# Constant products on TensorE at five places of the ending of a four-layer graph network

## The chip, the cores and the metric

The kernel runs on one core of a Trainium2 chip (trn2). The metric is the device time of one execution in microseconds. TensorE is written PE here, VectorE DVE, ScalarE ACT, GpSimd POOL and SyncE SP, as the profile does.

## The reference

Sixteen graphs of 512 nodes and 128 features, each with a dense 512 x 512 adjacency, go through four graph layers in float32. After each layer its result is added to the layer's input and normalised over the features:

```python
x = _layernorm(x + _L0_gnn_ref(...))   # silu(rmsnorm((eps*x + adj@x) @ W1 + b1)) @ W2 + b2
x = _layernorm(x + _L1_gnn_ref(...))   # D^-1/2 adj D^-1/2 (x @ W) + b
x = _layernorm(x + _L2_gnn_ref(...))   # the joint network, on rows 0 to 24 only
x = _layernorm(x + _L3_gnn_ref(...))   # softplus(xn @ W_self + (I - A_norm) @ xn @ W_neigh)
```

The joint network (layer 2) takes the first 25 nodes of a graph in five overlapping groups and runs two graph convolutions with ReLU on each group: 128 to 256 features, then 256 back to 128, with the normalised 25 x 25 adjacency of the group in front of each. The five results are added with softmax weights. All other rows pass layer 2 unchanged.

## The kernel before

**Passes.** Graphs are taken in pairs. `pairs_of` unrolls nine passes, t = 0 to 8, on each engine. In pass t the pair t goes through layer 0 and its adjacency is transposed (this part is under `if one`, true for t below 8), and the pair u = t - 1 goes through layers 1, 2 and 3 (under `if two_`, true for t above 0). `softplus` and the last normalisation of pair t - 2 come in pass t as well. In passes 1 to 7 layer 0's products of the new pair stand between the steps of the old pair. The ninth pass, t = 8, is the **ending**: `one` is false, so only the old pair's layers 1, 2 and 3 are left on TensorE, plus the last rows of both remaining pairs on the other engines.

**Order.** The order of the instructions on each engine is written out by hand; each engine works through its own list in order, and semaphores tie the lists together. `pe.wait_ge(x, n)` holds TensorE until semaphore x has reached n; `last.then_inc(x, 1)` raises it when the last product of a step is done. s = 0 or 1 is the graph within its pair.

**TensorE's list in the ending.** The 128 rows with the joints go first. `neighbours1` (L487) multiplies the scaled rows by the adjacency for columns 0 to 127 of both graphs, `project1` (L519) applies layer 1's weight to them, then come the other 384 columns: `neighbours1(0, j, 1)`, the products with the joints' adjacency (L718, `yg_ps`), `project1(0, 1)`, `neighbours1(1, j, 1)`, `project1(1, 1)`. The last of these waits for `yT_sb`, ScalarE's copy of the PSUM bank (ACT L868). Then the joint network: twenty records of 50 columns (L739, `hg_ps`); VectorE adds the bias and takes the maximum with 0 (DVE L1204, L1208, `hg_sb`); twenty more records of 50 columns with the second weights (L762, `vgT_ps`); VectorE copies (L1223, `vgT_sb`); two transposes (L775, `vg_ps`); VectorE copies (L1234, `vg_sb`); the product with the adjacency (L792, `og_ps`); VectorE adds and takes the maximum (L1242, L1246, `og_sb`); the weighted sum over groups (L806, `fused_ps`). `transpose_rest(s)` (L583) transposes the rows 128 to 511 of layer 3's input, in front of L806 for s = 0 and behind it for s = 1. Layer 3 follows: `values_rest` (L602), `neighbours3` (L626), `transpose_joints` (L591), `values_joints` (L611), `self3` (L638).

**The other engines in the ending.** VectorE's order from the joint network on is: hg, the rest of the statistics of the pair before, vgT, vg, `l2_norm_rest(0)` (L1119 three times and L1123, which wait for `rC13_sb`), og, `l2_norm_rest(1)`, the sum for the joints' rows (L1279) with its statistics (L1283, L1288), `l3_values` (L1271), `l2_norm` for the joints' rows (L1119, L1123, which wait for `rC0_sb`), then results of the pair before (L1082) and the end of layer 3 (L1331, L1336). POOL makes the scales by `pow`: a chain for the rest rows that ends in rC (L1485, `rC13_sb`), starting when `mv1_sb` is there, and a chain for the joints' rows (L1466 to L1485, `rC0_sb`), starting at `mv2_sb`. ScalarE copies layer 3's transposed input into xnT (L952, L960).

**Constant products before.** `keep_busy(n, width)` (L445) multiplies `warm`, a tile filled once with 0.5, by its own first 128 columns into bank 7; nobody reads the result. It is called at the very start (three times 512 columns) and once with 256 columns in the first pass.

**Bank 1** holds the rms rows and every second adjacency block in passes with a new pair, and the result of `neighbours3(1)`, which VectorE reads as `tz` (L1331, `tz_sb`).

Of the kernel before, what the change touches and what calls it, by code (L numbers as in the profile page):

```python
# [17 lines left out]
GRAPHS, NODES, D, HID = 16, 512, 128, 512  # L18
P = 128
# [45 lines left out]
def build(nc, x, adj, l0_eps, l0_w1, l0_b1, l0_rms, l0_w2, l0_b2, l1_w, l1_b, l2_w1, l2_b1, l2_w2,  # L65
# [8 lines left out]
    with ctx:  # L74
        def sb(name, shape):
            return ctx.enter_context(nc.sbuf_tensor(name, shape, fp32))

        def sem(name):
            return ctx.enter_context(nc.semaphore(name))
# [30 lines left out]
        warm = sb("warm", [P, NODES])  # L110

        def const(name, rows=P):
            a, w = cols[name]
            return con[0:rows, a:a + w]
# [74 lines left out]
        bank = [ctx.enter_context(nc.psum_tensor(f"bank{i}", [P, 512], fp32)) for i in range(8)]  # L189
# [107 lines left out]
        tz_sb = sem("tz_sb")  # L297
# [140 lines left out]
        def _(pe):  # L438
            mm = nc.tensor.matmul
            tp = nc.tensor.transpose  # L440

            def keep_busy(n, width=NODES):

                for _ in range(n):
                    mm(bank[7][:, 0:width], warm[:, 0:P], warm[:, 0:width], start=True, stop=True)  # L445

            pe.wait_ge(warm_sb, 1)
            keep_busy(3)
            pe.wait_ge(ident_in, 16)

            def body(t, h, q, one, two_):
                u = t - 1
                three = not (isinstance(t, int) and t < 2)
                first = t == 0
                def a(s):
                    return 2 * t + s + 1

                def c(s):
                    return 2 * u + s + 1
# [23 lines left out]
                def neighbours1(s, j, lo=0, hi=NB, done=y_ps):  # L483

                    if j == 0:
                        pe.wait_ge(x1s_sb, c(s))
                    last = mm(bank[3 + s][:, lo * P:hi * P], x1s[r][s][:, j, :], adjT[r][s][:, j, lo * P:hi * P],  # L487
                              start=(j == 0), stop=(j == NB - 1))
                    if j == NB - 1:
                        last.then_inc(done, 1)  # L490
# [23 lines left out]
                def project1(s, lo=0, hi=NB, ready=yT_sb, done=o1_ps, past=0):  # L514

                    pe.wait_ge(ready, c(s) - past)
                    b = bank[7] if s == 0 else bank[5 if one else 2]
                    for i in range(lo, hi):
                        last = mm(b[:, i * P:(i + 1) * P], yT[s][:, i * P:(i + 1) * P], wl1[:, :],  # L519
                                  start=True, stop=True)  # L520
                    last.then_inc(done, 1)

                def hidden(s, k):

                    if k == 0:
                        pe.wait_ge(aggT_sb, a(s))
                        if s == 0 and three:
                            pe.wait_ge(pre_sb, 2 * t - 2)
                        if first and s == 0:
                            pe.wait_ge(w1_in, 32)  # L530
                    if HB * s + k >= 3:
                        pe.wait_ge(hid_sb if first else sq_sb, 8 * t + HB * s + k - 2)
                    elif HB * s + k == 2 and two_:
                        pe.wait_ge(r1_sb, c(0))
                    mm(hidden_bank(s, k)[:, :], w1[:, k * P:(k + 1) * P], aggT[s][:, :],  # L535
                       start=True, stop=True).then_inc(hid_ps, 1)

                def sum_squares(s):

                    pe.wait_ge(sqsum, a(s))  # L540
                    if first and s == 0:
                        pe.wait_ge(ones_sb, 1)
                    if s:
                        pe.wait_ge(ssq_sb, a(0))
                    for i in range(NB):
                        last = mm(bank[4][:, 2 * i:2 * i + 1], sqT[s][:, 0, i * P:(i + 1) * P], ones[:, :],  # L546
                                  start=True, stop=True)
                    last.then_inc(ssq_ps, 1)

                def spread_rms(s):  # L550

                    pe.wait_ge(rms_sb, a(s))
                    if s:
                        pe.wait_ge(norm_sb, 4 * a(0))
                    for i in range(NB):
                        last = tp(bank[1][:, i * P:(i + 1) * P], rms[s][:, i:i + 1].to_broadcast([P, P]), ident)  # L556
                    last.then_inc(rms_ps, 1)

                def project0(s, k):

                    b = bank[7 if s == 0 else 4]
                    pe.wait_ge(silu_sb, 4 * a(s) - 4 + k + 1)
                    if first and s == 0 and k == 0:
                        pe.wait_ge(l0_in, 16 * L0_LOADS)
                        pe.wait_ge(hid_sb, HB + 2)
                    for i in range(NB):
                        last = mm(b[:, i * P:(i + 1) * P], hT[s][:, k, i * P:(i + 1) * P], w2[:, k, :],  # L569
                                  start=(k == 0 and i == 0), stop=(k == HB - 1 and i == NB - 1))  # L570
                    if k == HB - 1:
                        last.then_inc(o0_ps, 1)
# [141 lines left out]
                if two_:  # L714

                    pe.wait_ge(x2_sb, c(1))
                    for s in range(2):
                        last = mm(bank[6][:, s * GI:(s + 1) * GI], x2[s][:, :], ahatA[r][s][:, :],  # L718
                                  start=True, stop=True)
                    last.then_inc(yg_ps, 1)  # L720
                if not one:
                    project1(0, 1)
                    for j in range(NB):
                        neighbours1(1, j, 1)
                    project1(1, 1)
                if one:
                    hidden(1, 0)
# [5 lines left out]
                for k in range(HB2):  # L733
                    if one and k == 1 and not first:
                        sum_squares(0)
                    if two_:
                        for g in range(NG):
                            at = (k * NG + g) * 2 * JOINTS
                            last = mm(bank[5][:, at:at + 2 * JOINTS], gw1[:, g, k * P:(k + 1) * P],  # L739
                                      ygT[:, :, g, :], start=True, stop=True)  # L740
                if two_:
                    last.then_inc(hg_ps, 1)
                if one:

                    pe.wait_ge(bd_sb, t + 1)
                    pe.wait_ge(aggT_sb, a(1))
                    for g in range(2):
                        last = tp(bank[0][0:GI, P * g:P * g + GI], bd[g][0:GI, :], ident[0:GI, 0:GI])
                    last.then_inc(bdT_ps, 1)
                    if first:  # L750
                        spread_rms(0)
                        hidden(1, 3)
                    else:
                        hidden(1, 3)
                        spread_rms(0)
                if two_:

                    pe.wait_ge(hg_sb, u + 1)
                    for g in range(NG):
                        at = g * 2 * JOINTS  # L760
                        for k in range(HB2):
                            last = mm(bank[6][:, at:at + 2 * JOINTS], gw2[:, g, k, :], hg[:, k, g, :],  # L762
                                      start=(k == 0), stop=(k == HB2 - 1))
                    last.then_inc(vgT_ps, 1)
                if one:
                    pe.wait_ge(ahT_sb, t + 1)
                    for g in range(2):
                        last = mm(bank[0][:, P * g:P * g + GI], const("gather", GI), ahatT[q][g][0:GI, :],
                                  start=True, stop=True)
                    last.then_inc(ahA_ps, 1)  # L770
                if two_:

                    pe.wait_ge(vgT_sb, u + 1)
                    for s in range(2):
                        last = tp(bank[5][0:GI, s * D:(s + 1) * D], vgT[:, s, :, :].rearrange("p g i -> p (g i)"), ident)  # L775
                    last.then_inc(vg_ps, 1)
                if first:
                    project0(0, 0)
                    project0(0, 1)
                    sum_squares(1)  # L780
                    project0(0, 2)
                    project0(0, 3)
                    spread_rms(1)
                elif one:
                    project0(0, 0)
                    sum_squares(1)
                    project0(0, 1)
                if two_:

                    pe.wait_ge(vg_sb, u + 1)  # L790
                    for s in range(2):
                        last = mm(bank[6][0:GI, s * D:(s + 1) * D], ahatT[r][s][0:GI, :], vg[0:GI, s, :],  # L792
                                  start=True, stop=True)
                    last.then_inc(og_ps, 1)
                if one and not first:
                    spread_rms(1)
                    project0(0, 2)
                    project0(0, 3)
# [34 lines left out]
            def guard_prev(eng, what, t, k):  # L833
# [3 lines left out]
                eng.wait_ge(what, 2 * t - 4 + k)  # L837

            pairs_of(body)


# [730 lines left out]
```

## Time and profile before

| | us |
|---|---|
| median of three runs | 505.07 |
| lowest and highest of the three | 503.17, 508.43 |
| the profiled execution | 504.54 |
| its span, first to last instruction | 502.7 |
| TensorE busy | 469.6 |
| VectorE busy | 362.9 |
| ScalarE busy | 223.4 |
| POOL busy | 274.8 |
| mean granted clock of TensorE | 0.973 |

Times in the trace count from the first instruction. "Idle before" stands in brackets behind a group, with what ended it. A float32 product stands in the trace as two records, a transpose as one. Matmuls are pipelined, so consecutive records overlap: a record's mean duration is longer than the distance to the next. The clock column is the share of full speed that TensorE was granted, 1.00 for 2.4 GHz and 0.50 for 1.2 GHz.

### The profile page before, as it was taken

To read this page: it belongs to the slowest core of one execution; us is meant where nothing else is said; L and a number is where in the kernel's file an instruction comes from. 1 tells how busy PE (TensorE), PEld (TensorE's weight loads), DVE (VectorE), ACT (ScalarE), POOL (GpSimd) and SP (SyncE) were. 2 spreads that over 40 slices of the span, in tenths; PEclk is the share of its full clock that TensorE was granted. 3 is DMA by queue.
4 is the path that set the end of the run, shared out by engine and by line. 5 is a ranking of instruction groups with operands and counts; after the bars stand their busy time and mean duration, and the time that the engine had idled before them with its cause. 6 is when DMAs were issued, how large, how long until landed. Compare 5 with 4: busy or idle time off the path is not lost.

```text
span 502.7 us, 8215 instructions
## 1 busy us (share of the span) xinstructions
PE 469.6 (93%) x2888; PEld 358.0 (71%) x2888; DVE 362.9 (72%) x1199; ACT 223.4 (44%) x421; POOL 274.8 (55%) x392
## 2 busy tenths in 40 slices
PE   7877899999999999999999999999999999997891
PEld 4455559966689658986689657896489766895791
DVE  2677737885797668976597866976689766976566
ACT  3443375433852456334753447425663337513011
POOL 0364348743794367851795448842777427952522
PEclk9999999999999998999999998999999999999687
DMA  8650002400160001600042001600025001000002
GB/s 255 164 204 1 2 1 77 135 0 1 42 210 2 1 1 42 210 2 2 21 159 74 0 0 43 211 1 0 2 73 179 1 1 37 6 1 2 0 22 63
DMA packets 32751, 28.28 MB, mean 56 GB/s; under 512 B 4041, under 2 KB 24774, under 8 KB 32710
## 3 DMA queue, kind: packets, MB, share of 16 engines
q1 hardware_dynamic: 32710, 27.75, 17.1%
q8 instruction: 23, 0.38, 0.3%
q14 instruction: 18, 0.15, 0.1%
HBM read 23.55 MB, written 4.19 MB: 55 GB/s over the span
## 4 chain that ended last, share of the span: by engine, by line
PE 77%; DVE 15%; issue 3%; DMA 2%; POOL 1%; SPq 1%; ACT 0%; POOLq 0%; DVEq 0%
PE bank L626 11%; PE bank L535 11%; PE bank L502 10%; PE bank L487 9%; PE bank L569 6%; PE bank L480 5%; PE bank L762 4%; PE bank L519 3%; PE bank L638 3%; PE bank L546 3%; PE bank L739 3%; DVE hT L1114 3%; DVE x L1119 2%; PE bank L602 2%; DMA epsc<-L_gnn_epsilon 2%
## 5 line engine op out<-in xcount | busy, mean ns | idle before, releaser
L569 PE MATMUL bank<-w,hT 128*128 128x128 f32 x512 | 65.9, 277 | 3.4 <-ACT hT L935 3.3
L487 PE MATMUL bank<-adjT,x1s 128*128 128x512 f32 (+2 forms) x144 | 61.3, 547 | 3.1 <-DVE x1s L1299 3.1
L569 PEld LDWEIGHTS bank<-w,hT 128*128 128x128 f32 x512 | 60.9, 192 | 4.2 <-ACT hT L935 4.2
L535 PE MATMUL bank<-aggT,w 128*128 128x512 f32 x128 | 63.5, 620 | 0.2
L502 PE MATMUL bank<-adjT,xin 128*128 128x512 f32 x128 | 61.2, 594 | 1.1 <-DMA xin<-x 1.1
L626 PE MATMUL bank<-vs,adjT 128*128 128x128 f32 x512 | 61.5, 276 | 0.0
L935 ACT ACTIVATE hT<-hT,rmsc 128x512 f32<-128x512 f32 x64 | 42.9, 713 | 39.9 <-DVE hT L1114 39.8
L626 PEld LDWEIGHTS bank<-vs,adjT 128*128 128x128 f32 x512 | 59.5, 193 | 0.0
L863 ACT ACTIVATE adjT<-bank 128x512 f32<-128x512 f32 x64 | 37.9, 596 | 39.2 <-PE bank L480 39.2
L888 ACT ACTIVATE hT<-bank,b1c 128x512 f32<-128x512 f32 x56 | 40.5, 722 | 18.9 <-PE bank L535 18.9
L1413 POOL TENSOR_TENSOR vE<-mv,ln_eps 128x8 f32<-128x8 f32 (+1 forms) x8 | 3.8, 470 | 82.4 <-DVE mv L1038 82.4
L1532 POOL TENSOR_TENSOR x1b<-x,bl 128x512 f32<-128x512 f32 x16 | 27.9, 1743 | 35.8 <-DVE x L1294 35.8
L480 PEld LDWEIGHTS bank<-con,adjn_both 128*128 128x128 f32 x256 | 31.0, 141 | 22.9 <-issue 19.8
L1114 DVE TENSOR_TENSOR hT<-hT,bank 128x512 f32<-128x512 f32 x64 | 41.2, 675 | 4.1 <-PE bank L556 4.1
L1014 DVE TENSOR_REDUCE sums<-adjn_both 128x4 f32<-128x2048 f32 x16 | 35.9, 2278 | 8.5 <-DMA adjn_both<-adj 8.5
L890 ACT ACTIVATE sqT<-bank,b1c 128x512 f32<-128x512 f32 x56 | 40.7, 727 | 0.0
L1023 DVE SCALAR_TENSOR_TENSOR r<-bank,scal,x1b 128x128 f32<-128x128 f32 x64 | 18.2, 345 | 27.8 <-PE bank L519 27.8
L480 PE MATMUL bank<-con,adjn_both 128*128 128x128 f32 x256 | 37.9, 273 | 0.4 <-ACT adjT L863 0.4
L535 PEld LDWEIGHTS bank<-aggT,w 128*128 128x128 f32 x128 | 21.8, 194 | 22.8 <-ACT sqT L890 13.6
L1362 POOL TENSOR_TENSOR rs<-mv,half 128x4 f32<-128x4 f32 x32 | 35.0, 1092 | 2.5
L487 PEld LDWEIGHTS bank<-adjT,x1s 128*128 128x128 f32 x144 | 23.5, 191 | 16.1 <-issue 11.0
L878 ACT ACTIVATE vs<-pre 128x512 f32<-128x512 f32 x16 | 10.0, 629 | 53.9 <-DVE pre L1336 53.9
(146 smaller groups left out, 946.2 us busy)
## 6 DMA issues: line engine op xcount, KB each, us to landing
adjn_both<-adj SPq DMA_DIRECT2D x15, 1024.0 KB, 7.9
xin<-x SPq DMA_DIRECT2D x16, 256.0 KB, 7.6
out<-yout SPq DMA_DIRECT2D x16, 256.0 KB, 2.3
adjn_both<-adj SPq DMA_DIRECT2D x2, 512.0 KB, 4.1
gw<-L_gnn_W SPq DMA_DIRECT2D x1, 640.0 KB
gw<-L_gnn_W SPq DMA_DIRECT2D x5, 128.0 KB
w<-L_gnn_W SPq DMA_DIRECT2D x2, 256.0 KB, 6.1
con<-shape_constants SPq DMA_DIRECT2D x1, 268.5 KB, 8.1
```

Source lines behind the costliest of these rows:

```text
L480: last = tp(bank[j % 2][:, i * P:(i + 1) * P], adjn[s][:, i, j * P:(j + 1) * P], ident)
L487: last = mm(bank[3 + s][:, lo * P:hi * P], x1s[r][s][:, j, :], adjT[r][s][:, j, lo * P:hi * P], start=(j == 0), stop=(j == NB - 1))
L502: mm(bank[4 if s == 0 else 0][:, :], xin[q][s][:, j, :], adjT[q][s][:, j, :], start=(j == 0), stop=False)
L535: mm(hidden_bank(s, k)[:, :], w1[:, k * P:(k + 1) * P], aggT[s][:, :], start=True, stop=True).then_inc(hid_ps, 1)
L569: last = mm(b[:, i * P:(i + 1) * P], hT[s][:, k, i * P:(i + 1) * P], w2[:, k, :], start=(k == 0 and i == 0), stop=(k == HB - 1 and i == NB ...
L626: last = mm(bank[s][:, i * P:(i + 1) * P], adjT[r][s][:, j, i * P:(i + 1) * P], vs[s][:, j, :], start=(j == 1 and i == 0), stop=(j == 0 an ...
L863: A(adjT[q][s][:, j, :], bank[j % 2][:, :], ACT.Identity, accum_out=sums[q][:, 1, s, j:j + 1]).then_inc(adjT_sb, 1)
L888: A(hT[s][:, k, :], hidden_bank(s, k)[:, :], ACT.Identity, bias=b1c[:, k:k + 1]).then_inc(hid_sb, 1)
L890: A(sqT[s][:, k, :], hidden_bank(s, k)[:, :], ACT.Square, bias=b1c[:, k:k + 1]).then_inc(sq_sb, 1)
L935: A(hT[s][:, k, :], hT[s][:, k, :], ACT.Silu, scale=rmsc[:, k:k + 1]).then_inc(silu_sb, 1)
L1014: V.tensor_reduce(sums[q][:, 0, s, :], adjn[s][:, :, :], AX.X, ALU.add).then_inc(rowsum_sb, 1)
L1114: V.tensor_tensor(hT[s][:, k, :], hT[s][:, k, :], bank[1][:, :], ALU.mult).then_inc(norm_sb, 1)
```

## The change

`keep_busy` gets the bank as a parameter. Five calls are added, all only in the ending and all into bank 1: 256 columns between `neighbours1(1, j, 1)` and `project1(1, 1)`, with a wait for `tz_sb` of the pass before ahead of it; 512 columns behind L739; 256 behind L762; 256 behind L775; 512 behind L792. Each stands after the semaphore increment of the step before it, so the other engines are told of that step first. Ten matmul records with their weight loads are added; nothing is removed.

```diff
-            def keep_busy(n, width=NODES):
+            def keep_busy(n, width=NODES, at=7):
 
                 for _ in range(n):
-                    mm(bank[7][:, 0:width], warm[:, 0:P], warm[:, 0:width], start=True, stop=True)
+                    mm(bank[at][:, 0:width], warm[:, 0:P], warm[:, 0:width], start=True, stop=True)
@@ -722,6 +722,8 @@
                     for j in range(NB):
                         neighbours1(1, j, 1)
+                    pe.wait_ge(tz_sb, 2 * u)
+                    keep_busy(1, NODES // 2, 1)
                     project1(1, 1)
@@ -740,6 +742,8 @@
                 if two_:
                     last.then_inc(hg_ps, 1)
+                    if not one:
+                        keep_busy(1, NODES, 1)
@@ -762,6 +766,8 @@
                     last.then_inc(vgT_ps, 1)
+                    if not one:
+                        keep_busy(1, NODES // 2, 1)
@@ -774,6 +780,8 @@
                     last.then_inc(vg_ps, 1)
+                    if not one:
+                        keep_busy(1, NODES // 2, 1)
@@ -792,6 +800,8 @@
                     last.then_inc(og_ps, 1)
+                    if not one:
+                        keep_busy(1, NODES, 1)
```

## Rows read from the trace of the kernel before

**Rows 1.** The page: busy times, granted clock in 40 slices, the L502 group.

```profile
PE 469.6 (93%) x2888; PEld 358.0 (71%) x2888; DVE 362.9 (72%) x1199; ACT 223.4 (44%) x421; POOL 274.8 (55%) x392
...
PEclk9999999999999998999999998999999999999687
...
L502 PE MATMUL bank<-adjT,xin 128*128 128x512 f32 x128 | 61.2, 594 | 1.1 <-DMA xin<-x 1.1
```

**Rows 2.** Busy time and clock by stretches: length, engines, PEclk, DMA share, GB/s.

```profile
189.00:192.00 3.00, 3.00 (x27) 2.76 (x26) 2.33 (x9) 3.00 (x6) 1.88 (x3) 1.00 0.08 24
193.00:195.00 2.00, 2.00 (x6) 0.86 (x5) 1.70 (x4) 0.20 (x1) 1.92 (x3) 0.50 0.44 131
452.00:455.00 3.00, 1.67 (x15) 1.48 (x14) 2.86 (x7) 0.28 (x1) 0.90 (x2) 1.00 0.00 0
465.50:468.50 3.00, 2.36 (x22) 2.23 (x20) 2.46 (x11) 0.00 (x0) 0.68 (x2) 1.00 0.00 0
469.00:482.50 13.50, 12.10 (x48) 10.43 (x49) 7.14 (x32) 1.34 (x2) 7.70 (x19) 0.50 0.00 0
```

**Rows 3.** TensorE's instructions in order of time, the ending: start, duration, group.

```profile
464.75 0.94 PE L519 MATMUL bank<-wl,yT 128*128 128x128 f32 x6 [0.58 <-ACT yT L868]
...
469.08 4.51 PE L762 MATMUL bank<-hg,gw 128*128 128x50 f32 x20 [1.23 <-DVE hg L1208]
474.10 0.79 PE L775 MATMUL bank<-con,vgT 128*125 128x128 f32 x2 [0.51 <-DVE vgT L1223]
475.41 1.22 PE L792 MATMUL bank<-vg,ahatT 125*125 125x128 f32 x4 [0.52 <-DVE vg L1234]
...
478.83 0.90 PE L583 MATMUL bank<-con,xh 128*128 128x128 f32 x3
...
482.09 3.08 PE L626 MATMUL bank<-vs,adjT 128*128 128x128 f32 x24
485.00 0.38 PE L591 MATMUL bank<-con,xh 128*128 128x128 f32 x2
485.22 2.84 PE L626 MATMUL bank<-vs,adjT 128*128 128x128 f32 x24
```

**Rows 4.** TensorE's instructions in order of time, the start of the kernel.

```profile
6.60 0.60 PE L445 MATMUL bank<-warm 128*128 128x256 f32 x2
```

**Rows 5.** POOL's instructions in order of time, the ending.

```profile
472.64 1.32 POOL L1485 TENSOR_TENSOR rC<-vC,half 128x6 f32<-128x6 f32 x1
...
479.92 0.20 POOL L1466 TENSOR_TENSOR tB<-mv,ln_eps 128x2 f32<-128x2 f32 x1 [4.70 <-DVE mv L1288]
...
481.95 0.70 POOL L1485 TENSOR_TENSOR rC<-vC,half 128x2 f32<-128x2 f32 x1
```

**Rows 6.** VectorE's instructions in order of time, the ending.

```profile
455.08 0.68 DVE L1331 TENSOR_TENSOR xh<-bank,scal 128x512 f32<-128x512 f32 x1
...
475.27 0.85 DVE L1119 TENSOR_SCALAR x<-r,mv,rAB 128x128 f32<-128x128 f32 x3
...
478.73 0.49 DVE L1279 TENSOR_TENSOR r<-bank,x 128x128 f32<-128x128 f32 x2
...
482.81 0.34 DVE L1119 TENSOR_SCALAR x<-r,mv,rAB 128x128 f32<-128x128 f32 x1
...
483.76 0.29 DVE L1123 TENSOR_TENSOR xh<-x,rC 128x128 f32<-128x128 f32 x1
```

**Rows 7.** ScalarE's instructions in order of time, the ending.

```profile
479.77 0.67 ACT L952 ACTIVATE xnT<-bank,betac,gammac 128x384 f32<-128x384 f32 x1 [1.39 <-PE bank L583]
```

**Rows 8.** Groups of instructions by form, TensorE, 452 to 493 us.

```profile
L762 PE MATMUL bank<-hg,gw 128*128 128x50 f32 x20 | 4.5, 419 | 1.2 <-DVE hg L1208 1.2
L602 PE MATMUL bank<-wneigh,xnT 128*128 128x128 f32 x12 | 2.8, 417 | 0.0
```

**Rows 9.** Groups of instructions by form, TensorE, 395 to 452 us, the pass before.

```profile
L762 PE MATMUL bank<-hg,gw 128*128 128x50 f32 x20 | 2.4, 277 | 0.2 <-DVE hg L1208 0.2
L602 PE MATMUL bank<-wneigh,xnT 128*128 128x128 f32 x12 | 1.5, 275 | 0.0
```

## The prediction

> **What bounds the kernel now.** I read the page first. TensorE is busy 469.6 of 502.7 us, VectorE 362.9, and the 40 slices of granted clock (12.6 us each) are nines with two single eights until the last three, 6, 8 and 7 [rows 1]. So TensorE bounds the eight passes that have a successor, but the change doesn't touch them: all five places lie behind "not one", which is true in the ending alone, from about 452 us to the end at 502.7. Only what happens there counts.
>
> Next the clock by stretches [rows 2]. It is 1.00 up to 468.5 and 0.50 over 469.0 to 482.5. So TensorE went from its upper level (2.4 GHz) to its lower (1.2 GHz) at about 469, in front of the second weight products of the joint network, and stayed there for 13.5 us.
>
> Then TensorE's order of time [rows 3]. It idles 0.58 us in front of the last layer-1 products (waiting for ScalarE's yT), 1.23 us in front of L762 (VectorE's hg), 0.51 us in front of L775 (vgT) and 0.52 us in front of L792 (vg). The first four insertions go into these four gaps; the fifth stands behind L792. Last, the orders of time of POOL [rows 5], VectorE [rows 6] and ScalarE [rows 7], because a faster TensorE helps only until the next of them is late.
>
> **What half clock costs.** The twenty L762 records took 4.5 us busy (419 ns mean) here and 2.4 us (277 ns) in the pass before; the twelve L602 records 2.8 against 1.5 [rows 8, 9]. L775 (0.79 us), L792 (1.22) and the two groups of L583 (0.90 for the one shown) [rows 3] would take a little over half. L626's first group took 3.08 against 2.84 us for the later one of the same count [rows 3]. TensorE alone could give back 2.1 + 1.3 + 0.3 + 0.6 + 0.8 + 0.2 = 5.3 us. That is a ceiling.
>
> **The products added.** Behind no wait but one, each pair of records starts as soon as its predecessor is done. For 512 columns I take the page's L502 row: 61.2 us for 128 records, 0.48 each, 0.96 us for a product of two [rows 1]. A 256-column product took 0.60 us with its tail at the start of the kernel [rows 4]; half of 0.96 is the lower bound, 0.48.
> - Behind the 384-column layer-1 products: 0.48 to 0.60 into a gap of 0.58. Its follower, project1, feeds the statistics that start POOL's chain, so an overrun is on the path: 0 to 0.1 us, I take 0.05. The added wait for tz_sb is on VectorE's tz of the pass before, done at 455.08 + 0.68 = 455.76, eight microseconds earlier [rows 6]; nothing queues behind it.
> - 512 columns behind L739: 0.96 into 1.23, nothing.
> - 256 columns behind L762 and behind L775: 0.48 to 0.60 into 0.51 and 0.52, so 0 to 0.1 each. They lie in front of a slack of about 1 us (below), so I take 0. Without that cover they would cost 0.2 together.
> - 512 columns behind L792: 0.96, followed by transpose_rest(0), which waits for VectorE anyway (below): 0 at full clock.
>
> All write bank 1, which was last read near 455.8 and is next used by the third L626 group; no one waits for these products.
>
> **Whether the clock then holds.** The trace doesn't show it, so I bound it by both outcomes. What the rows show of the engine before a fall: in 465.5 to 468.5 it was busy 2.36 of 3.00 us with the 50-column products, and the clock fell. In 189 to 192 it was busy 3.00 of 3.00, with 50-column and one-column products, and in 193 to 195 the clock was 0.50. In 452 to 455 it was busy only 1.67 of 3.00, with 128-column products, and the clock stayed at 1.00 [rows 2]. Idle time alone therefore doesn't order these cases; narrow products go ahead of both falls. Wide products fill what the change puts there, before 469 and after each later joint step. The held stretch is the nearest row to what it would then look like, so I take "holds".
>
> The Trainium skill ("TensorE: Matmul & The Clock Gate", "Why this matters for your kernels") names long idle gaps between bursts as what brings the slow clock. Here the longest gap was 1.23 us, shorter than the gap it names, and at 189 to 192 there was none, yet the clock fell: row and rule differ. By the rule, filling short gaps changes nothing, which is the second rival's time instead of the sum's.
>
> **The path at full clock, step by step.**
> 1. L762 starts at 469.08 as before, since hg comes from VectorE. It ends at 469.08 + 2.4 = 471.5 instead of 473.6.
> 2. vgT's copy, L775 at half its time, vg's copy: about 0.45 + 0.5 + 0.45, so VectorE is done with vg at about 472.95. L792 is done by 473.6 and the 512 columns behind it by 474.6.
> 3. Now VectorE comes to l2_norm_rest(0) (L1119), which waits for POOL's rC. POOL wrote it at 472.64 + 1.32 = 473.96 [rows 5], from statistics made at full clock long before, so this doesn't move. Before, VectorE began it at 475.27, behind vg [rows 6]. After, it begins at 474.00. Of TensorE's 2.5 us up to here 1.27 count; the rest becomes a wait for POOL. This is also the slack of 1 us named above. Everything on VectorE up to the joint statistics follows: l2_norm_rest(0), og, l2_norm_rest(1), r (478.73 before, 477.46 after) [rows 6]. The first transposes wait for xh of l2_norm_rest(0), at 475.4, after the fifth insertion has ended.
> 4. POOL's second chain starts at 479.92 - 1.27 = 478.65 and ends at 482.65 - 1.27 = 481.38 [rows 5]. Before, VectorE took it up at 482.81 only, behind the second vs; after, vs is earlier, and it starts at 481.42, a gain of 1.39. Its last xh, done at 484.05 before, is done at 482.66 [rows 6].
> 5. TensorE: the second transposes start at 477.55 (478.83 - 1.27) and take 0.5; ScalarE's xnT 0.67 [rows 7] to 478.8; the second half of L602 0.75; L626's first group runs from about 479.35 to 482.05, against 485.0 before. Of these 2.95 us the joint rows' xh gives back a part: the second L591 transpose can start at 482.70 only, where nothing waited before. The second L626 group then starts at 482.81 instead of 485.22 [rows 3].
> 6. Behind it nothing changes: TensorE runs without a gap to 492.1, then VectorE and POOL make the last rows. VectorE's yout and statistics of the pair before keep their place; their rs comes 1.38 us earlier and is wanted 2.4 earlier, with a slack of 1.1 before, so it just fits.
>
> Sum: 485.22 - 482.81 = 2.4, less 0.05: **2.35 us** off a span of 502.7. The profiled execution took 504.54 us, so 502.2 by its own time. Its time is 0.5 below the median of the three shown (505.07), which would give 502.7. I predict 502.4.
>
> **Rivals.**
> *The fall isn't there in most executions, or isn't the ending's own.* The two single eights of the page [rows 1], one of them the 0.50 of 193 to 195 [rows 2], are falls in passes whose code is the same as that of passes without one; where a fall comes is partly chance. Against it: only the ending has both narrow products and idle gaps. Then nothing is gained and the first insertion costs 0.05 to 0.1: 505.1.
> *The clock falls all the same* (the case on the other side). The place is L762. The first two insertions are over before 469 and cost nothing; behind L762 a 256-column product takes about 0.87 to 1.0 us at half clock in a gap of 0.51, +0.35 to 0.45; behind L775 the same, +0.35; behind L792 512 columns take about 1.75 and stand in front of transpose_rest(0) and of the og product, which every later step needs: +1.7. Sum +2.4, so 506.9. It decides as soon as the clock is at 0.50 at L762 and stays there through L792. An earlier rise, brought by the wide product, would make it less.
> *The clock falls later*, between L775 and L583. L762 is then fast and step 3's 1.27 stays, step 5's gain goes: 503.3.
> *All of the ceiling counts*, because POOL isn't in the way: 504.5 - 5.3 = 499.2. Against it stands POOL's 473.96.
>
> **How the numbers follow.** Forecast 0.66; fall absent 0.12; falls all the same 0.08; falls later 0.10; ceiling 0.04. A measurement of this kernel can tell about 1% from no change; 1% is 5 us, more than the forecast, the absent fall, the later one and the slower case. Faster by over 1% is the ceiling and some luck with medians, 0.05; slower by over 1% needs more than the slower rival's 2.4 us, 0.02; within 1% 0.93. The three times of before lie 5.3 us apart, and a median may sit 1.5 us off by falls in the long part alone: TensorE was busy throughout 193 to 195 at 0.50 [rows 2], half of which, 1.0 us, is the least that this one cost. Range 500.0 to 505.8: it leaves out the ceiling and most of the slower case.
>
> **What would show it.** Right: clock 1.00 from 469 to 482; L762 near 277 ns mean; VectorE's L1119 with an idle wait for POOL's rC near 474; L591's second transpose waiting for xh, near 482.7; L762 still starting near 469.1. Wrong: 0.50 at L762 with L792's successor late; L519's last group later than 464.8 by more than 0.1; or VectorE without a wait at L1119, which would mean that TensorE, not POOL, still sets that step.

## The result, and the profile after

The changed kernel took 502.79 us, median of 20 runs (500.4 to 505.38), against 505.47 for the kernel before, also of 20 (502.77 to 508.49). The ratio is 0.994, with a 95% interval from 0.9921 to 0.996: 0.6% faster, about 3.0 us. The prediction was 502.4 us, and 2.35 us off the profiled span. Ratios, here and below, leave out executions over 1.5% slower than the fastest of the same kernel, which are two in all (508.92 and 510.95 us, with the moved step).

The page, its granted clock in 40 slices:

```profile
PEclk9999999999999999999989999999989999999997
```

The 6 and 8 near the end are gone [rows 1 for before]; what is left at the end is the stretch in which TensorE has no more work. Two single eights stand in the long part, as before, in other slices. The same in stretches of the ending (length, busy time of the engines, clock, DMA share, GB/s):

```profile
464.00:467.00 3.00, 3.00 (x24) 2.46 (x23) 2.45 (x11) 0.00 (x0) 0.67 (x2) 1.00 0.00 0
467.50:481.00 13.50, 11.54 (x77) 8.90 (x77) 8.62 (x36) 1.34 (x2) 7.87 (x19) 1.00 0.00 0
```

The clock is 1.00 where it had been 0.50 [rows 2]. TensorE in order of time:

```profile
458.72 0.71 PE L718 MATMUL bank<-ahatA,x 128*128 128x125 f32 x4 [0.18 <-DVE x L1056]
...
462.52 0.59 PE L445 MATMUL bank<-warm 128*128 128x256 f32 x2
463.26 0.94 PE L519 MATMUL bank<-wl,yT 128*128 128x128 f32 x6
464.04 2.33 PE L741 MATMUL bank<-ygT,gw 128*128 128x50 f32 x20
466.20 1.09 PE L445 MATMUL bank<-warm 128*128 128x512 f32 x2
467.59 2.43 PE L766 MATMUL bank<-hg,gw 128*128 128x50 f32 x20 [0.30 <-DVE hg L1218]
469.86 0.66 PE L445 MATMUL bank<-warm 128*128 128x256 f32 x2
...
474.01 0.55 PE L583 MATMUL bank<-con,xh 128*128 128x128 f32 x3 [0.91 <-DVE xh L1133]
...
480.80 0.70 PE L591 MATMUL bank<-con,xh 128*128 128x128 f32 x2
481.33 2.84 PE L626 MATMUL bank<-vs,adjT 128*128 128x128 f32 x24
```

L766, the L762 of before, takes 2.43 us instead of 4.51 [rows 3]. The constant products stand in the gaps, and where the first transposes (L583) had followed at once TensorE now idles 0.91 us: it has become early there. VectorE in order of time shows for whom:

```profile
472.50 0.86 DVE L1129 TENSOR_SCALAR x<-r,mv,rAB 128x128 f32<-128x128 f32 x3 [1.02 <-POOL rC L1495]
...
475.89 0.48 DVE L1289 TENSOR_TENSOR r<-bank,x 128x128 f32<-128x128 f32 x2
...
479.85 0.35 DVE L1129 TENSOR_SCALAR x<-r,mv,rAB 128x128 f32<-128x128 f32 x1 [0.98 <-POOL rC L1495]
...
480.82 0.29 DVE L1133 TENSOR_TENSOR xh<-x,rC 128x128 f32<-128x128 f32 x1
...
494.94 1.11 DVE L1092 TENSOR_SCALAR yout<-pre,mv,rs 128x128 f32<-128x128 f32 x4 [0.41 <-POOL rs L1372]
```

Both x groups (L1119 before) now wait for POOL's rC, 1.02 and 0.98 us; before, neither did [rows 6].

**A measure for the ending.** From the start of the L718 group to the end of the last yout group it took 494.94 + 1.11 - 458.72 = 37.33 us, against 39.75 before (460.21 to 499.96). So 2.42 us came from the ending. The profiled span fell by 3.9 us; the other 1.5 is the start of L718, 460.21 against 458.72, and belongs to the passes in front, which the change doesn't touch: 0.7 us lie ahead of the first L718 (71.09 against 70.40), 0.8 us come from the places of the two falls in each trace (last experiment). The median's 2.7 and the ratio's 3.0 us lie above the 2.42; the ratio's interval, 2.0 to 4.0 us, includes it. Below, "the ending" is this measure, read in one profiled execution of each kernel: 37.33 and 37.34 us in two executions of the changed kernel.

The held clock isn't the profiled execution's alone. The mean granted clock of a whole execution was 0.981 on average over these 20 executions of the changed kernel, and 0.968 over 29 of the kernel before, taken with the last experiments. A stretch of 13.8 us at half clock in some 500 us lowers that mean by 0.014.

### The profile page after: what moved, and what is told of

It reads as the page before. It is cut to its first block, busy times and chain, and to the rows that moved or that the text cites. A ratio compares the mean times of both kernels' runs of the same rounds, so it can differ in the third digit from the quotient of the medians.

```text
span 498.8 us, 8235 instructions
## 1 busy us (share of the span) xinstructions
PE 468.8 (94%) x2898; PEld 354.9 (71%) x2898; DVE 362.8 (73%) x1199; ACT 223.4 (45%) x421; POOL 275.2 (55%) x392
## 4 chain that ended last, share of the span: by engine, by line
PE 75%; DVE 15%; issue 4%; POOL 2%; DMA 2%; SPq 1%; ACT 0%; POOLq 0%; DVEq 0%
PE bank L535 11%; PE bank L626 11%; PE bank L502 10%; PE bank L487 10%; PE bank L569 6%; PE bank L480 5%; PE bank L766 3%; PE bank L519 3%; PE bank L638 3%; PE bank L546 3%; DVE x L1129 3%; DVE hT L1124 3%; PE bank L741 2%; PE bank L602 2%; DMA epsc<-L_gnn_epsilon 2%
## 5 line engine op out<-in xcount | busy, mean ns | idle before, releaser
L626 PE MATMUL bank<-vs,adjT 128*128 128x128 f32 x512 | 61.3, 275 | 0.0
L502 PE MATMUL bank<-adjT,xin 128*128 128x512 f32 x128 | 61.1, 593 | 0.0
L626 PEld LDWEIGHTS bank<-vs,adjT 128*128 128x128 f32 x512 | 59.2, 192 | 0.0
```

The source lines that it names most:

```text
L502: mm(bank[4 if s == 0 else 0][:, :], xin[q][s][:, j, :], adjT[q][s][:, j, :], start=(j == 0), stop=False)
L626: last = mm(bank[s][:, i * P:(i + 1) * P], adjT[r][s][:, j, i * P:(i + 1) * P], vs[s][:, j, :], start=(j == 1 and i == 0), stop=(j == 0 an ...
```

## The experiments

Two questions: what holds the clock (the kind of the products or the filled time), and what bounds the ending once it holds.

**Only the product behind hg** (the diff is against the changed kernel).

```diff
-                    pe.wait_ge(tz_sb, 2 * u)
-                    keep_busy(1, NODES // 2, 1)
+                    pe.wait_ge(tz_sb, 2 * u)
...
                     last.then_inc(vgT_ps, 1)
-                    if not one:
-                        keep_busy(1, NODES // 2, 1)
...
                     last.then_inc(vg_ps, 1)
-                    if not one:
-                        keep_busy(1, NODES // 2, 1)
...
                     last.then_inc(og_ps, 1)
-                    if not one:
-                        keep_busy(1, NODES, 1)
```

> Of the five products only the 512 columns behind L741 (hg) are left. Theory W (the clock falls after a stretch of narrow products, and a wide product in that stretch prevents it): the clock is 1.00 at the second weight products, which take about 2.4 us as in the changed kernel, and VectorE waits for POOL's rC about 1 us; but the stretch behind them has again few columns, so the clock may fall some microseconds later, between 471 and 477. Of the 2.4 us that the change brought in the ending 1.3 to 2.4 stay. Theory I (every idle gap must be filled): the gaps of 0.5 us behind L762 and L775 are open again, and the clock falls there, which costs the same as in the kernel before, a gain under 0.5 us.

Measured: 504.47 us, ratio 0.9974 (0.9951 to 0.9997); ending 37.69 us. By stretches of its trace:

```profile
466.00:474.00 8.00, 6.59 (x49) 5.51 (x48) 5.23 (x24) 0.49 (x1) 3.66 (x8) 1.00 0.00 0
475.00:481.00 6.00, 4.53 (x16) 3.36 (x17) 4.62 (x19) 1.16 (x2) 2.45 (x5) 0.50 0.00 0
482.00:490.00 8.00, 8.00 (x72) 7.85 (x71) 5.57 (x25) 0.90 (x3) 2.45 (x6) 1.00 0.12 35
```

The second weight products run at full clock (277 ns mean); the clock falls behind them, at 474.2, and is back at 481.2. In this execution the one product keeps 39.75 - 37.69 = 2.06 of 2.42 us. Its ratio leaves a gain of 0.0003 to 0.0049, too wide to size this; the ending is the cleaner measure, because falls in the long part don't enter it, but it is one execution.

**All but that one.**

```diff
                     last.then_inc(hg_ps, 1)
-                    if not one:
-                        keep_busy(1, NODES, 1)
```

> The changed kernel without the 512 columns behind L741; the other four stay. Theory W: the clock falls at about the place where it fell before, in front of or in L762, since nothing wide stands between the layer-1 products and the gap of 1.2 us; then the products behind L762, L775 and L792 run at half clock, 0.9 to 1.8 us each in gaps of 0.5 us, and the ending is 0 to 2.4 us longer than in the kernel before. If the first product alone suffices (it stands in front of the narrow ones): no fall, the whole 2.4 us gained.

Measured: 503.26 us, ratio 0.9961 (0.9935 to 0.9987); ending 38.51 us. Its stretches:

```profile
468.50:474.50 6.00, 6.00 (x26) 5.37 (x26) 1.78 (x7) 0.00 (x0) 4.58 (x9) 0.50 0.00 0
475.50:490.00 14.50, 12.84 (x107) 11.82 (x105) 10.56 (x41) 2.94 (x6) 3.55 (x9) 1.00 0.13 37
```

The clock falls about where it fell before (9.1 us after the start of L718, against 8.6), but it stays down for 7.0 us, 467.6 to 474.6, not for 13.8 (468.8 to 482.6 in the kernel before): with the later products in place half the gain, 1.24 us, is kept. I had expected no gain, since I priced the later fillers at half clock throughout and left out that they may also bring the clock back. The intervals of this kernel's ratio and of the one with only the hg product overlap, and the medians have the two in the other order (503.26 against 504.47 us); how much each product is worth rests on one profiled execution each.

**The same time filled with narrow products.**

```diff
-                    keep_busy(1, NODES // 2, 1)
+                    keep_busy(2, 50, 1)
...
-                        keep_busy(1, NODES, 1)
+                        keep_busy(4, 50, 1)
```

and in the same way at the other three places.

> All five places stay filled for the same time, but with products of 50 columns (two in place of one of 256, four in place of one of 512). Theory I (idle time counts): the clock stays at 1.00 and the gain stays, 2.4 us in the ending. Theory W (what the products are counts): the clock falls as in the kernel before, near L762, and the fillers at half clock (0.22 us a record) push L775, L792 and the og product back; the ending is 0 to 2 us longer than before the change.

Measured: 505.57 us, ratio 0.9999 (0.9966 to 1.0031); ending 40.23 us, 0.48 longer than before the change. Its stretches, and TensorE's order of time:

```profile
466.00:468.50 2.50, 2.46 (x22) 2.46 (x23) 1.48 (x7) 0.00 (x0) 0.00 (x0) 1.00 0.00 0
...
471.00:484.00 13.00, 13.00 (x61) 12.71 (x61) 6.30 (x27) 1.34 (x2) 6.34 (x15) 0.50 0.00 0
```

```profile
468.98 1.05 PE L445 MATMUL bank<-warm 128*128 128x50 f32 x8
470.37 4.47 PE L766 MATMUL bank<-hg,gw 128*128 128x50 f32 x20 [0.33 <-DVE hg L1218]
...
477.77 1.78 PE L445 MATMUL bank<-warm 128*128 128x50 f32 x8
```

The fillers take the same time as the wide ones at full clock (1.05 against 1.09 us behind hg), the gap is as small (0.33 against 0.30), and yet the clock falls and stays at 0.50 for the whole stretch, with TensorE busy 13.00 of 13.00 us. In front of L519 the narrow filler left 0.20 us idle where the wide one left none. The mean clock over all ten executions was 0.968, that of the kernel before. So filled time did not hold the clock here, and wide products in the same places did.

This is also nearly the rival "the clock falls all the same": 0.48 us, not the 2.4 that I had priced. Counted from the start of L718, L800 began 15.27 us after it, against 15.20 for the same products before, so the fillers behind L766 and L781 cost 0.07. The filler behind L800 took up 1.58 us (477.77 to 479.35) and put the first transposes 1.3 us back (17.86 against 16.56). Of that 0.75 was left at the second transposes, because they had waited for VectorE before, and 0.48 at the second L626 group.

**Slack in front of POOL's rC: a second wide product behind hg.**

```diff
-                        keep_busy(1, NODES, 1)
+                        keep_busy(2, NODES, 1)
```

(behind hg_ps only)

> The 512 columns behind L741 twice, about 1.8 us in a gap of 1.23 us, so L762 starts about 0.6 us later. Theory P (POOL's rC sets when VectorE's l2_norm_rest begins, with 1.0 us of slack in front of it): the wait of 1.02 us at L1129 shrinks to about 0.4 and the span of the ending is unchanged, within 0.1 us. Rival (TensorE's chain still sets the end): 0.6 us longer than the changed kernel.

Measured: 502.09 us, ratio 0.9941 (0.9918 to 0.9965); ending 37.35 us, unchanged. VectorE, in order of time:

```profile
473.99 0.86 DVE L1129 TENSOR_SCALAR x<-r,mv,rAB 128x128 f32<-128x128 f32 x3 [0.73 <-POOL rC L1495]
```

The wait shrank from 1.02 to 0.73 us, so vg came 0.29 later, and the ending didn't move. TensorE's delay is real but in front of POOL; I had sized it at 0.6.

**A faster rC, with and without the change.** These two kernels leave out the last power of POOL's chain for the rest rows of the last pair: rC there is vC times -0.5, not the inverse root.

```diff
-                    G.tensor_tensor(rC[b], vC[b], power, ALU.pow).then_inc(done, 1)
+                    G.tensor_tensor(rC[b], vC[b], power, ALU.mult if lo and ending(t) else ALU.pow).then_inc(done, 1)
```

In the changed kernel:

> The changed kernel with POOL's last power of the rest rows' chain in the ending replaced by a product (the scale of those rows is then not the inverse root): 1.32 us become about 0.2. Theory P: rC comes 1.1 us earlier, VectorE's wait of 1.02 us at L1129 goes, VectorE is bound by vg instead, and everything behind it comes 1.0 us earlier, so the ending is 1.0 us shorter than the changed kernel's. Rival: if the wait for POOL didn't set the end, no change.

Measured: 501.18 us, ratio 0.9942 (0.9906 to 0.9979); ending 36.24 us, 1.09 shorter than the changed kernel's. VectorE:

```profile
472.41 0.42 DVE L1244 COPY vg<-bank 125x256 f32<-125x256 f32 x1 [0.57 <-PE bank L781]
472.75 0.86 DVE L1129 TENSOR_SCALAR x<-r,mv,rAB 128x128 f32<-128x128 f32 x3
```

No wait is left; x follows vg. In the kernel before:

> The kernel before with the same replacement in POOL's chain. Theory P: with TensorE at half clock rC was not what VectorE waited for (it came 1.3 us before vg was copied), so nothing changes, within 0.2 us of the kernel before. Rival: if POOL's chain bounded that kernel too, 1.1 us shorter.

Measured: 505.48 us, ratio 1.0005 (0.9971 to 1.0039); ending 39.83 us, against 39.75. The same shortening is worth 1.1 us in the ending with the clock up and nothing with it down. That shows that the bound moved from TensorE to POOL, and that POOL's rC took about 1.1 us of TensorE's gain.

**512 columns at the first place.**

```diff
-                    keep_busy(1, NODES // 2, 1)
+                    keep_busy(1, NODES, 1)
                     project1(1, 1)
```

> The changed kernel with 512 instead of 256 columns in front of the last layer-1 products, about 0.9 us in a gap of 0.54 us. By the step that put this insertion on the path to POOL's chain: L519's last group, the statistics, POOL's rest chain and the end of the ending all 0.35 to 0.45 us later than in the changed kernel. Rival (slack there too): no change.

Measured: 502.17 us, ratio 0.9929 (0.9892 to 0.9967); ending 37.39 us, 0.06 longer. Neither of the expected outcomes, 0.35 to 0.45 or nothing at all, but near the second:

```profile
461.24 1.02 PE L445 MATMUL bank<-warm 128*128 128x512 f32 x2
...
462.10 0.83 PE L519 MATMUL bank<-wl,yT 128*128 128x128 f32 x6
```

The two records take up 462.10 - 461.24 = 0.86 us, less than my 0.96, and the place is larger than the idle time of 0.58 us: the filler's first record starts under the tail of the record before. L519's last group begins 4.66 us after L718 (at 457.44) instead of 4.54 and, at 0.83 instead of 0.94 us, ends nearly on time. The idle time shown in front of a matmul group is too small a measure of what fits into it.

**Only the two 512-column products** (behind hg and behind og; the first experiment's diff without its last part).

> Only the two 512-column products are left, behind L741 (hg) and behind the og products. The hg product alone kept 2.06 of the 2.40 us (its clock fell 474.5 to 481.3 us). If the second wide product stands in time before that fall, no fall comes and the ending is as in the changed kernel, 42.4 us from the end of x1s to the last store; if what counts is the stretch of L762 to L792 between them, a fall comes at about 471 to 475 and 0.3 to 1 us are lost.

Measured: 502.45 us, ratio 0.9948 (0.992 to 0.9976); ending 37.42 us. The clock:

```profile
474.00:477.00 3.00, 3.00 (x10) 1.81 (x11) 2.22 (x8) 0.00 (x0) 1.85 (x3) 0.53 0.00 0
478.00:490.00 12.00, 11.57 (x99) 11.15 (x100) 8.48 (x36) 1.64 (x4) 3.55 (x9) 1.00 0.15 44
```

So a fall came, within the expected place, but at a point where VectorE and POOL set the pace, and only 0.09 us went. My 0.3 to 1 us was too much. The other three products are worth next to nothing here; only one execution was profiled, and another place of the fall might cost more.

**A step moved in passes 1 to 7.**

```diff
                     hidden(1, 1)
-                    hidden(1, 2)
+                    if first:
+                        hidden(1, 2)
...
                     if one and k == 1 and not first:
+                        hidden(1, 2)
                         sum_squares(0)
```

> The changed kernel with one more step moved in passes 1 to 7: hidden(1, 2), a product of 512 columns that the pass needs anyway, comes between the two halves of the joint network's first products, where 50-column and one-column products otherwise follow each other for 3 us. Theory W: the falls of the clock in the long part (two in the kernel before at 192 and 308 us, two in the changed one at 250 and 366) no longer come there, 1 to 3 us less in the median. Rival: the move delays ScalarE's work on the hidden rows by about 1.2 us per pass and costs that much where TensorE then waits, or the falls are not tied to that stretch: no gain or some us longer.

Measured: 504.64 us over all ten executions, ratio 0.9966 (0.9921 to 1.001), no better than the changed kernel's 0.994. A pass without a fall went from 57.45 us (L718 at 185.23 and 242.68 in the changed kernel) to 57.70 (185.70 to 243.40), because TensorE now waits for ScalarE's ygT in front of the joint products:

```profile
188.38 1.32 PE L743 MATMUL bank<-ygT,gw 128*128 128x50 f32 x10 [0.30 <-ACT ygT L935]
```

Seven passes of 0.25 us eat 1.8 us, and one fall still came, so the wide product in the middle doesn't rule them out. But it came in another place. In the twelve profiles without the moved step the 24 falls between the first and the last L718 all came 6.3 to 7.1 us after an L718, behind the 50-column and one-column products that the moved step splits. With the step moved none came there; the one fall, at 370.2, came 11.4 us after L718:

```profile
368.23 2.63 PE L768 MATMUL bank<-hg,gw 128*128 128x50 f32 x20 [0.96 <-DVE hg L1220]
```

It follows the next twenty narrow products. This fits the reading that narrow products go ahead of a fall; whether falls became rarer, one profiled execution can't tell, since two other kernels also had only one.

**VectorE's wait for rC split.** The ending again, as the faster rC pointed to it: x needs only rAB.

```diff
+                    if rC_ready is not None:
+                        dve.wait_ge(rC_ready, u + 1)
                     dve.wait_ge(x3_done, c(s))
                     V.tensor_tensor(xh[s][:, lo:hi, :], x3[s][:, lo:hi, :],
...
-                    dve.wait_ge(rC13_sb, u + 1)
-                    l2_norm(s, 1, NB, x3_rest_sb, xh_rest_sb)
+                    if ending(t):
+                        dve.wait_ge(rest_step, 6 * u + 6)
+                        l2_norm(s, 1, NB, x3_rest_sb, xh_rest_sb, rC13_sb)
...
+                    if ending(t):
+                        dve.wait_ge(joint_step, 6 * u + 6)
...
+                        l2_norm(s, 0, 1, x3_sb, xh_sb, rC0_sb if ending(t) else None)
```

> The changed kernel with VectorE's wait for rC split in the ending: L1129 (x minus mean times rAB) waits only for rAB, which POOL finishes 1.4 us (rest rows) and 0.8 us (joint rows) before rC, and the wait for rC stands in front of L1133. Theory P: the rest rows' x no longer waits (vg bounds it, 1.0 us earlier, less what L1133 then waits for rC), the joint rows gain 0.4 us more: ending 1.2 to 1.4 us shorter than the changed kernel, ratio to the kernel before near 0.992. Rival: the time is only moved to another wait (ScalarE's xnT or VectorE's own queue) and under 0.5 us come through.

Measured: 501.17 us, ratio 0.9924 (0.9899 to 0.9948); ending 36.21 us, 1.12 shorter than the changed kernel's. VectorE:

```profile
472.91 0.85 DVE L1129 TENSOR_SCALAR x<-r,mv,rAB 128x128 f32<-128x128 f32 x3
...
474.01 0.56 DVE L1135 TENSOR_TENSOR xh<-x,rC 128x384 f32<-128x384 f32 x1 [0.25 <-POOL rC L1504]
...
480.54 0.29 DVE L1135 TENSOR_TENSOR xh<-x,rC 128x128 f32<-128x128 f32 x1 [0.43 <-POOL rC L1504]
```

x starts with vg done, and of the wait of 1.02 us 0.25 is left in front of xh. Counted from L718, the sum for the joints' rows (r) comes 0.82 us earlier than in the changed kernel, and the joints' rows add another 0.3, since their xh now waits 0.43 us for their own rC. I had expected 1.2 to 1.4 us in all. This version beats both kernels in its median; its ratio's interval overlaps that of the changed kernel, so against that one the 1.12 us of the ending is the evidence.

**The changed kernel once more,** beside the last two.

> The changed kernel itself, on the same chip as the two others: ending 42.4 us from the end of x1s to the last store, whatever falls the long part has; total about 1.2 us longer for each pass with a fall.

Measured: 502.42 us, ratio 0.994 (0.9912 to 0.9968); ending 37.34 us. For the long part, the first profile of the changed kernel is the clearer: L718 in three passes, and the clock between.

```profile
185.23 0.60 PE L718 MATMUL bank<-ahatA,x 128*128 128x125 f32 x4
...
242.68 0.60 PE L718 MATMUL bank<-ahatA,x 128*128 128x125 f32 x4
...
301.35 0.60 PE L718 MATMUL bank<-ahatA,x 128*128 128x125 f32 x4
```

```profile
187.00:190.00 3.00, 2.97 (x18) 1.88 (x16) 2.34 (x6) 3.00 (x8) 2.83 (x3) 1.00 0.00 0
...
250.00:253.00 3.00, 3.00 (x13) 2.07 (x11) 2.19 (x5) 1.58 (x3) 2.60 (x4) 0.54 0.30 87
```

The pass without a fall took 57.45 us, the one with it 58.67: the fall cost 1.22 us. From the sixth to the seventh of the eight L718 groups one cost less: there the kernel before took 58.22 us at full clock (L718 at 360.73 and 418.95), the changed one 58.68 with its second fall (358.78 to 417.46), 0.46 us more. At full clock TensorE had idled 0.96 us in that pass in front of L762, waiting for VectorE's hg, and with the fall it no longer did. Between the first and the last L718 the profiled executions had one to three falls, in the same code (the kernel with the moved step aside), and eight of the thirteen had one more ahead of the first L718, beginning at 35.4 to 37.2 us. That is a part of why runs of one kernel lie 5 us apart; whether it is all of it isn't shown.

## Why the prediction was right

To set the times side by side, 1.49 us (460.21 - 458.72) are taken off the predicted ones.

- *The clock holds*: shown, 1.00 throughout 467.5 to 481. The reason given, that narrow products go ahead of a fall and wide ones prevent it, held in the pair of wide and narrow fillers, which fill the same places for about the same time at full clock. The places of the falls in the long part fit it too: they moved when a wide product was put between the narrow ones (the experiment with the moved step).
- *Steps 1 and 2*: L762 at 469.08 became 467.59, exactly; its 2.4 us were 2.43.
- *Step 3, POOL's rC stops the gain*: VectorE's x predicted at 474.00, that is 472.51; it was 472.50, with the wait. The two faster-rC kernels show that it was this wait and that it wasn't there before.
- *Step 4*: r predicted at 475.97, was 475.89; the last xh predicted done at 481.17, was 480.82 + 0.29 = 481.11.
- *Step 5*: the second L626 group predicted at 481.32, was 481.33. On the way the first L626 group was misjudged by 0.25 us (predicted at 477.86, was 478.11); this stayed hidden, because the second L591 transpose waits for the joint rows' xh, as step 5 says.
- *Step 6*: the last term just fits, as said: POOL's rs is done at 484.70, VectorE uses it at 484.87.
- *The first insertion's 0.05*: nothing. L519's last group begins 4.54 us after L718 in both kernels. The row for 512 columns (0.48 a record) was too dear: 0.43 is what a record took up.
- *The sum*: 2.35 predicted, 2.42 in the ending. Of the 5.3 us that TensorE could have given back, under half came through. That the medians also fell by what was forecast (505.07 to 502.4, measured 505.47 to 502.79) is in part luck: other sets of executions of the kernel before had medians of 504.74 to 505.32.
- *The slower rival's price*, 2.4 us, was the weakest number, and no row of the kernel before has a wide product at half clock. With narrow fillers the fall cost 0.48 above the kernel before. Without the hg product the two 256-column products did run at half clock (0.98 us taken up behind L764, 0.85 behind L779) and L798 still began 15.22 us after L718, against 15.20 before, where I had priced the two at 0.7 to 0.8 together (0.2 of that is L764, which ended sooner because the fall came later); then the clock came back and 1.24 was kept. I had left that as a remark and not sized it.

What stays open: why a given pass has a fall and the next, with the same instructions, has not; whether the three 256-column products are needed for other places of the fall; and what it is about the wide products that holds the clock, their columns or their fewer and longer records, since 50 columns were tried only against 256 and 512.

## What to carry to other kernels

Where TensorE's clock falls, look at what it ran and not only at how long it idled: small products back to back can go ahead of a fall, and one product of 512 columns in a gap that is there anyway held the clock here through the twenty products behind it. Then follow the step behind on the other engines before counting the time given back; here a chain of small POOL operations, begun earlier and independent of the clock, held back at least 1.1 us, and waiting only for the operand that is needed first brought those out.

## What I had not expected of the hardware

Filling the gaps with 50-column products kept TensorE busy 13.00 of 13.00 us and left it at half clock for all of them. With wide products behind it a half-clock stretch ended after 7.0 us instead of 13.8. That the products ended it is read from one execution of each; where the fall came later (only the product behind hg) a stretch of 7 us stands without them. And a 512-column product (0.86 us) all but fitted in front of an instruction whose shown idle time was 0.58 us, at a cost of 0.06.
